# Latent output projection inside the self-attention's block, loads one stage ahead, ScalarE functions in pairs

## What was changed

- The latent projection loses its block. Its matmuls are issued by the self-attention's TensorE program (six tiles ahead of turning the first half, two after), and VectorE adds a tile to X and takes that tile's statistics at once.
- In the self-attention the first queries go to banks of their own, and key rows are evacuated per feature half with a wait each; in the second attention ScalarE takes both halves of the first block.
- The second attention's weights, and its value buffer with zeros and ones already in it (128 x 4352 fp32), are loaded during the first expert stage, after the coefficients of tile 2 and ahead of weight tile 4 and the coefficients of tile 3. The time mixing's weights are loaded, and its constants formed on GpSimd, during the second attention.
- The time mixing projects the first half's keys ahead of turning the second half; the orders of TensorE, ScalarE and VectorE are rearranged, and Ln, Exp and Sigmoid of ScalarE are taken for two units at a time.

```diff
-def latent_attention(nc, sems, X, xnT, ident, M, V, src, raw, s_raw, KV, rope, s_rope):
+def latent_attention(nc, sems, xnT, ident, M, ctx_all, src, raw, s_raw, KV, rope, s_rope):
...
-        s_o, s_x = sem("o"), sem("x")
-        psO = [psS[0], psM]
-        with nc.Block() as block:
-            @block.tensor
-            def _(pe):
...
-                for t in range(TILES):
-                    dve.wait_ge(s_o, t + 1)
-                    dve.tensor_tensor(X[:, t, :], X[:, t, :], psO[t % 2][:, 0:HID], ALU.add).then_inc(s_x, 1)
-def head_attention(nc, sems, name, X, ident, w, s_w, mask_value, latent, loads):
+def head_attention(nc, sems, name, X, ident, w, s_w, mask_value, latent, loads, vblk=None, s_vblk=None, later=None, front=None):
...
-        s_D2, s_vd, s_vz = sem("D2"), sem("vd"), sem("vz")
+        s_D2, s_vd = sem("D2"), sem("vd")
+        s_lo, s_lx = sem("lo"), sem("lx")
+        KEYS_OUT = [[(s_ka, 1), (s_kd, 1)], [(s_ka, 2), (s_kd, 2)]] if shared else [
+            [(s_ka, 1), (s_ka, 2)], [(s_ka, 3), (s_kd, 1)]]
         NV = BATCH // 2
+
+        def query_bank(blk, c):
+
+            return psS[1][c] if shared and blk == 0 else psP[c]
...
-                if not shared:
+                if later is not None:
                     pool.wait_ge(s_c2, 1)
-                    for k in range(2):
-                        last = pool.memset(vblk[64 * k:64 * k + 64, :, :, 2 * DH + k:2 * DH + k + 1], 1.0)
-                    last.then_inc(s_z, 1)
+                    later.constants(pool)
...
+                def latent_out(t):
+
+                    if t >= 2:
+                        pe.wait_ge(s_lx, t - 1)
+                    for pj in range(8):
+                        last = pe.matmul(psS[0][t % 2][:, 0:HID],
+                                         front[0][:, pj, 2 * t:2 * t + 2, :].rearrange("p b s -> p (b s)"),
+                                         front[1][:, pj, :], start=(pj == 0), stop=(pj == 7))
+                    last.then_inc(s_lo, 1)
...
                     for c in range(HC):
                         if blk:
                             pe.wait_ge(s_q, c + 1)
+                            pe.wait_ge(*KEYS_OUT[0][c])
                         product(psP[c], wk, kin, c, blk, s_k)
                     for c in range(HC):
-                        pe.wait_ge(s_kd if c else s_ka, blk + 1)
-                        product(psP[c], wq, qin, c, blk, s_qp)
+                        if blk or not shared:
+                            pe.wait_ge(*KEYS_OUT[blk][c])
+                        product(query_bank(blk, c), wq, qin, c, blk, s_qp)
...
-                for n in ("wk", "wq", "wv", "wo") if shared else ("lat", "wk", "wv"):
-                    pe.wait_ge(s_w[n], 16)
                 if shared:
+                    for t in range(H + 2):
+                        latent_out(t)
                     turned(0)
+                    for t in range(H + 2, TILES):
+                        latent_out(t)
+                    pe.wait_ge(s_w["wk"], 16)
                     pe.wait_ge(s_xa, HC)
                     keys(0)
                 else:
+                    for n in ("lat", "wk", "wv", "wq", "wo"):
+                        pe.wait_ge(s_w[n], 16)
                     keys(0)
-                    for g in range(EARLY):
+                    for g in range(2):
                         latent_values(g)
-                    for n in ("wq", "wo"):
-                        pe.wait_ge(s_w[n], 16)
                     turned(0)
+                    for g in range(2, EARLY):
+                        latent_values(g)
                 turned(1)
+                pe.wait_ge(s_w["wq"], 16)
                 pe.wait_ge(s_xa, HC)
                 queries(0)
                 pe.wait_ge(s_c2, 1)
-                pe.wait_ge(s_z, 1 if shared else 2)
+                pe.wait_ge(s_z, 1)
                 scores(0)
                 pe.wait_ge(s_xa, HC + 1)
                 pe.wait_ge(s_xd, 1)
                 keys(1)
                 scores(1)
                 queries(1)
+                for n in ("wv", "wo"):
+                    pe.wait_ge(s_w[n], 16)
                 if not shared:
                     for g in range(EARLY, NV):
                         if g < EARLY + 2:
...
                 root(0)
                 if not shared:
-                    even_keys(0, 0, 2)
-                root(1)
-                if not shared:
-                    even_keys(0, 2, HPR)
-                for c in range(HC):
-                    token_rows(0, c)
-                if shared:
-                    even_keys(0, 0, HPR)
+                    masked_keys(0, 0)
+                    masked_keys(0, 1)
+                    root(1)
+                    for c in range(HC):
+                        token_rows(0, c)
+                else:
+                    for c in range(HC):
+                        token_rows(0, c)
+                    root(1)
+                    masked_keys(0, 0)
                 token_rows(1, 0)
                 query_rows(0)
-                even_keys(1, 0, HPR)
+                masked_keys(1, 0)
                 exps(0)
                 query_rows(1)
                 exps(1)
                 if not shared:
-                    act.wait_ge(s_z, 2)
...
+                    if step == 1 and later is not None:
+                        later.decay(act)
...
-                def variances(half):
+                def statistics(n):
+
+                    if shared:
+                        dve.wait_ge(s_lo, n + 1)
+                        dve.tensor_tensor(X[:, n, :], X[:, n, :], psS[0][n % 2][:, 0:HID], ALU.add).then_inc(s_lx, 1)
+                        dve.wait_ge(s_lx, n + 1)
+                    return dve.bn_stats(stats[:, n, :], X[:, n, :])
+
+                def variances(half, last):
 
                     T = slice(H * half, H * half + H)
...
 
-                    dve.wait_ge(s_z, 2)
+                    dve.wait_ge(s_vblk, 16)
...
-                variances(0)
+                for n in range(H):
+                    last = statistics(n)
+                variances(0, last)
+                if shared:
+                    last = statistics(H)
                 normalise(0)
-                variances(1)
+                for n in range(H + (1 if shared else 0), TILES):
+                    last = statistics(n)
+                variances(1, last)
                 normalise(1)
                 dve.tensor_copy(identb[:, :], ident[:, :]).then_inc(s_z, 1)
                 if shared:
+                    odd_keys(0)
                     last_rows()
-                odd_keys(0)
-                if not shared:
+                else:
                     for g in range(2):
                         value_rows(g, (0, 1))
...
                 weights(2)
+                if more is not None:
+                    more(sp)
                 for j in range(4, NT):
                     load(j)
...
+class TimeMixer:
...
+    def loads(self, sp):
+
+        sp.dma_start(self.table[:], self.src["tm_cols"]).then_inc(self.s_cols, 16)
+        for n, t, s in zip("kvro", self.w, self.s_w):
+            sp.dma_start(t[:], self.src["tm_w" + n]).then_inc(s, 16)
+        sp.wait_ge(self.s_w[3], 16)
+
+    def decay(self, act):
+
+        act.wait_ge(self.s_cols, 16)
+        act.activation(self.shift[:, 0, :], self.cols["time_decay"][:, :], ACT.Exp).then_inc(self.s_pd, 1)
+
+    def constants(self, pool):
...
+        pool.wait_ge(self.s_cols, 16)
+        for m, n in enumerate(("mix_k", "mix_v", "mix_r")):
+            pool.tensor_copy(self.mixer[:, m, 0, :], cols[n])
+            last = pool.tensor_scalar(self.mixer[:, m, 1, :], cols[n], -1.0, 1.0, ALU.mult, ALU.add)
+        link(last)
+        for m in range(3):
+            pool.wait_ge(self.s_w[m], 16)
+            for back in range(2):
+                for ic in range(HC):
+                    pool.tensor_scalar(self.wm[m][back][:, ic, :], self.w[m][:, ic, :], self.mixer[:, m, back, ic:ic + 1],
+                                       None, ALU.mult).then_inc(self.s_scaled, 1)
+        pool.wait_ge(self.s_pd, 1)
+        pool.tensor_copy(shift[:, 2, :], cols["current_token_weight"])
+        pool.tensor_scalar(shift[:, 3, :], cols["current_token_weight"], -1.0, None, ALU.mult)
+        link(pool.tensor_scalar(shift[:, 1, :], shift[:, 0, :], -1.0, None, ALU.mult))
+        link(pool.tensor_copy(dec[:, :, :], shift[:, 1, :].unsqueeze(2).broadcast_to([P, HC, BLK])))
+        link(pool.memset(dec[:, :, :].rearrange("p c (b t) -> p c b t", t=SEQ)[:, :, :, 0:1], NEG))
...
                 turned(0)
-                turned(1)
-                pe.wait_ge(s_mixed, 4)
                 pe.wait_ge(s_pad, 1)
                 pe.wait_ge(s_xa, 2)
                 for c in range(HC):
                     project(0, 0, c, kr[0][c], s_k)
+                turned(1)
+                project(1, 0, 0, vs[0][0], s_v)
                 pe.wait_ge(s_xa, 3)
                 pe.wait_ge(s_xd, 1)
```

(180 more changed lines are left out.)

66 lines of the change are left out of this document (3 added, 63 removed).

## The program it belongs to

```python
def _L0_xattn_ref(...):
    ...
    ctx_lat = jnp.einsum('bhsd,hkd->bshk', ctx_c, w_kc_kv)
    out = ctx_lat.reshape(b, s, H * K) @ Wo.T
...
def _L0_attn_ref(x, W_q, W_k, W_v, W_o):
    ...
    probs = jax.nn.softmax(scores, axis=-1)
    out = jnp.einsum('bhqk,bkd->bqd', probs, v)
...
def _L1_attn_ref(...):
    x = _layer_norm(hidden_state, ln_w, ln_b)
    sx = jnp.concatenate([jnp.zeros((B, 1, H), x.dtype), x[:, :-1, :]], axis=1)
    xk = sx + mix_k * (x - sx)
    ...
    def step(carry, kv):
        ...
        out = (e_prev * num + e_cur * vt) / (e_prev * den + e_cur)
        dpn = decay + norm
        new_norm = jnp.maximum(dpn, kt)
        e_d = jnp.exp(dpn - new_norm)
        e_k = jnp.exp(kt - new_norm)
        return ((e_d * num + e_k * vt, e_d * den + e_k, new_norm), out)
    ...
    rwkv = jnp.einsum('bth,oh->bto', r * wkv, Wo)
...
x = x + _L0_xattn_ref(_layernorm(x, axis=-1), ctx_512, ...)
x = x + _L0_attn_ref(_layernorm(x, axis=-1), ...)
x = x + _L0_ffn_ref(_layernorm(x, axis=-1), ...)
x = x + _L1_xattn_ref(_layernorm(x, axis=-1), ctx_512, ...)
x = x + _L1_attn_ref(_layernorm(x, axis=-1), ...)
x = x + _L1_ffn_ref(_layernorm(x, axis=-1), ...)
```

## Where the time went without the edit

| what | value |
|---|---|
| time, median of 3 (lowest to highest) | 1473.92 us (1471.55 to 1474.7) |
| profiled execution: its own time, its span | 1471.91 us, 1469.9 us |
| busy share of TensorE / VectorE / ScalarE / GpSimd | 91% / 57% / 49% / 60% |
| 687 to 711 us, first attention up to its scores: TensorE busy, granted clock | 14.48 of 24.00 us, 0.79 |
| 1007 to 1034 us, second attention up to its scores | 20.68 of 27.00 us, 0.62 |
| 1086 to 1107 us, time mixing up to its first scan | 10.04 of 21.00 us, 0.59 |
| 1107 to 1163 us, time mixing: TensorE, VectorE, ScalarE busy | 46.19, 44.95, 39.37 of 56.00 us |
| 1211 to 1470 us, last expert stage: TensorE busy, granted clock | 253.06 of 259.00 us, 1.00 |
| 2048 KB load lw_wq of the first stage, issue to landing | 19.1 us |

### One profiled run, no edit

The page is one execution under the profiler, slowest core; times in us unless marked ns, Lnnn a source line. Parts: engine busy times, 40 slices in busy tenths (PEclk is TensorE's granted clock), DMA queues, the critical chain, the costliest instruction groups (busy, mean ns, idle before and its releaser), DMA issues. The chain is left out here.

```text
span 1469.9 us, 21536 instructions
## 1 busy us (share of the span) xinstructions
PE 1340.5 (91%) x7304; PEld 986.6 (67%) x7304; DVE 843.4 (57%) x1670; ACT 722.1 (49%) x1332; POOL 885.7 (60%) x582
## 2 busy tenths in 40 slices
PE   6699999999999999977868999997959699999998
PEld 5477777776777777646335788884544368888886
DVE  4677777776777777723665333336667863333333
ACT  0467777676677776620424333332536443333332
POOL 1189999999999999970362555553031145555553
PEclk8799999999999999988988899997979799999999
DMA  9000000000000000000001443420000124343341
GB/s 294 25 1 24 23 23 24 23 23 25 23 24 23 24 23 24 0 1 29 1 4 42 126 125 101 125 79 26 1 30 0 45 68 112 104 114 111 106 119 58
DMA packets 48463, 79.19 MB, mean 54 GB/s; under 512 B 3868, under 2 KB 31788, under 8 KB 47952
## 3 DMA queue, kind: packets, MB, share of 16 engines
q1 hardware_dynamic: 48368, 77.98, 18.5%
HBM read 76.58 MB, written 1.38 MB: 53 GB/s over the span
## 5 line engine op out<-in xcount | busy, mean ns | idle before, releaser
L710 DVE TENSOR_REDUCE la_nm<-la_psS 128x1 f32<-128x400 f32 (+1 forms) x512 | 287.6, 573 | 65.6 <-PE la_psS L464 40.7
L541 POOL TENSOR_TENSOR la_PS<-la_PS,la_PT 128x1024 f32<-128x1024 f32 x128 | 303.4, 2370 | 14.5 <-ACT la_PT L649 0.5
L649 ACT ACTIVATE la_PT<-la_psE 128x512 f32<-128x512 f32 x384 | 228.0, 599 | 157.3 <-PE la_psE L488 142.1
L1483 POOL TENSOR_TENSOR f_hlo<-f_h,f_hhi 128x512 fp32r<-128x512 f32 x116 | 150.3, 1297 | 235.2 <-ACT f_hhi L1669 235.2
L1817 DVE TENSOR_TENSOR f_t<-f_psU,f_cw 128x512 f32<-128x512 f32 x104 | 71.9, 692 | 281.0 <-PE f_psU L1543 281.0
L1669 ACT ACTIVATE f_hhi<-f_h 128x512 fp32r<-128x512 f32 x116 | 73.3, 632 | 257.9 <-DVE f_h L1821 239.8
L464 PE MATMUL la_psS<-la_KThi,la_Q 128*128 128x400 f32 (+1 forms) x512 | 178.2, 371 | 8.5 <-DVE la_Q L701 6.5
L500 PE MATMUL la_psV<-la_PT,KV 128*64 128x256 f32 x1536 | 184.5, 383 | 0.0
L487 PE MATMUL la_psE<-la_Q,la_KThi 128*128 128x512 f32 (+1 forms) x416 | 168.4, 405 | 2.3 <-issue 2.3
L488 PE MATMUL la_psE<-la_Qm,la_KTlo 128*128 128x512 f32 (+1 forms) x416 | 165.2, 397 | 0.0
L500 PEld LDWEIGHTS la_psV<-la_PT,KV 128*64 128x64 f32 x1536 | 104.9, 137 | 62.5 <-issue 16.0
(11 more groups left out here) (372 smaller groups left out, 2505.2 us busy)
## 6 DMA issues: line engine op xcount, KB each, us to landing
f_Wraw<-in_f_stream SPq DMA_DIRECT2D x58, 384.0 KB, 4.5
f_cw<-f_combine SPq DMA_DIRECT2D x86, 256.0 KB, 4.0
raw<-in_ctx SPq DMA_DIRECT2D x16, 768.0 KB
lw_wq<-in_wq SPq DMA_DIRECT2D x1, 2048.0 KB, 19.1
lw_wo<-in_woT SPq DMA_DIRECT2D x1, 2048.0 KB, 23.3
f_cw<-f_combine SPq DMA_DIRECT2D x4, 448.0 KB, 3.7
lw_wkcq<-in_wkcqT SPq DMA_DIRECT2D x1, 1536.0 KB, 13.7
f_cw<-f_combine SPq DMA_DIRECT2D x4, 384.0 KB, 3.8
```

The lines of the kernel that those rows point to most:

```text
L541: pool.tensor_tensor(s[:, 1:3, :], s[:, 1:3, :] if n else t[:, 0:2, :], t[:, 2 + 2 * n:4 + 2 * n, :], ALU.add).then_inc(s_add, 1)
L649: act.activation(weights_of(qt, kt), psE[kt % 3][0:rows(kt), :], ACT.Exp).then_inc(s_ex, 1)
L710: dve.tensor_reduce(nm[:, k, c:c + 1], psS[c % 2][:, 0:min(b, KEYS) - a], AX.X, ALU.max).then_inc(s_mx, 1)
L1483: pool.tensor_tensor(hlo[blk][:, :], h[blk][:, :], hhi[blk][:, :].bitcast(F32), ALU.subtract).then_inc(s_hlo, 1)
```

## Timing with the edit

Change in run time: -1.4%.

The changed kernel took 1451.12 us (median of four executions, 1450.09 to 1453.23), the kernel before 1472.74 us in the same comparison (1468.54 to 1474.7). The ratio is 0.9857, with a 95% interval from 0.9834 to 0.9879: 21.6 us less. The profiled execution of the changed kernel took 1450.15 us with a span of 1448.4 us (before 1469.9), at a mean granted clock of 0.957 (before 0.948). Busy time hardly moved (TensorE 1339.9 us after 1340.5, VectorE 837.3 after 843.4), so nearly all of the gain is idle time that went away.

A forecast was written before the change was run, and what follows sets the result against it. The two expert stages were taken as bound by TensorE and keeping their work; gains came from serial stretches where TensorE waits. 11 + 5.5 + 8.5 - 5 = 20 us, so 1454 us, range 1446 to 1463.

The forecast's parts named there:

- First attention: Latent projection's end to first scores: half the statistics and normalising pass under projections 4 to 7; scores about 11 us earlier.
- Second attention: Start of second attention: weights already there start keys about 5 us earlier, zero fill leaves GpSimd; gain 5.5 us.
- Time mixing: First half projected before turning the second: first scan about 1101 us, last residual about 1154 instead of 1163.0; gain 8.5.
- The stall of 5 us in the first expert stage: Expert tile 3's coefficients queue behind about 2.9 MB of early loads, 10 us at 294 GB/s: about 5 us lost.
- The way to slower: Early loads hold the expert stage 18 us or more, GpSimd's constants slow VectorE in second attention: 1478 us; slower 0.03.

## Looking back

### Why the prediction came near, and where it missed

The main cause of the outcome is that three serial gaps on TensorE's path were filled, each by work or a transfer that was there before. With the latent projection put back into its own block, the way to the first attention's scores grew by 9.17 us; with the second attention's weights loaded late, the way to its scores grew by 6.70 us; with time mixing's second half turned before the first half's projection, that stage grew by 5.50 us. The kernel went from 1472.7 to 1451.1 us; 1454 was forecast, with 1446 to 1463 as the range. The forecast took 20 us off in four terms; the traces show 21.5 us less. That the total came within 1.5 us is in part luck, as the points on the stall and on what the sum left out show.

- **First attention, 11 us forecast.** The step was that statistics, normalising and turning of the first half pass under the later projections, and only keys, queries and a copy stay behind the last one. Measured: 10.85 us less (52.74 to 41.89 us), 9.24 us from the last projection to the first scores instead of 23.03. Of this, 9.17 us are the overlap; 1.68 us stayed even without it. Part of the 9.17 is TensorE's clock: the keys' products, which follow the projection at once, ran at 1.00 and took 3.60 us; with the projection in its own block they came after a wait, ran at 0.61 and took 5.88.
- **Second attention, 5.5 us forecast.** Measured: 5.74 us less (24.59 to 18.85 us). The step named three sources: weights already there, no zero fill, turning between value groups. Only the first is borne out as a gain of its own: with the weights late and the other two kept, the stretch took 25.55 us, no better than the 24.59 of before, and from the keys' start to the scores it took 18.59 us after the change and 19.56 before, where kernels with the same code differ by 1.2 us. The keys' start, 5 us earlier by the forecast, came 4.8 us earlier (5.03 to 0.26 us after the stage's statistics).
- **Time mixing, 8.5 us forecast.** Measured: 8.14 us less, 6.25 up to the first scan (5.3 were forecast) and 1.89 after it (3.2 would have been left). With the projection in its own block and with the weights late, this stage's code is the same; there the split was 5.2 and 2.8 us, so the split is not firm, and the sum (69.4 to 69.6 us) is. The step that failed is "afterwards VectorE's own work of some 45 us and the paired Ln and Exp, without four of the table loads": the pairs do not belong in it. With Ln and Exp single again the stage took 0.56 us more, as VectorE has other work during a table load. VectorE's two waits for ScalarE's inverse, 3.86 and 1.60 us, are gone also then; that the new order of VectorE's work removed them is what remains, and was not run alone.
- **The stall of 5 us in the first expert stage.** The mechanism held: tile 3's coefficients took 11.5 us from issue to landing behind 3072 KB of early loads (2.9 MB by the forecast) instead of 6.1, and VectorE waited 6.15 us for them. The size was not settled. In the changed kernel tile 3 came 55.05 us after the stage's start instead of 52.98, that is 2.07 us later, and the stage ended 1.25 us later; in three other kernels with the same loads and the same code in this stage (the projection in its own block, both halves turned first, single functions) it ended 4.66, 1.22 and 3.05 us later, and VectorE waited 8.15, 6.42 and 9.80 us. The rate was not the error: 294 GB/s were assumed, and from 795.25 us, where the early loads begin, to 811.62 us, where tile 3's coefficients had landed, the mean was 313. Taking only the 896 KB of weights out of the queue brought tile 3 to 51.66 us, at 4.79 us of waiting for TensorE and none for a transfer. That is earlier than in the kernel before, where TensorE ran part of this stretch at a granted clock of 0.83 (809.78 to 829.78 us) and here at 1.00; so part of the loads' price may be hidden in that difference.
- **What the sum left out.** It had no term for work that the change does not touch. The rest of the second attention took 1.96 us more and the last expert stage 2.25 us more, the first attention's rest 1.40 us less and the latent context 0.83 us less, 1.98 us more together. The three gains came to 24.7 us where 25 were forecast, and the stall to 1.25 where 5 were; so the total is close because the stall came out 3.75 us smaller in this trace and these 1.98 us stood against it.
- **The way to slower** was that early loads run at the pace of the 2048 KB load of the first stage, 19.1 us to land, and hold the expert stage 18 us. The 2176 KB load landed in 9.6 us, and that stage ended 1.25 us later, 4.66 at most in the kernels with the same loads. It also had GpSimd's constants slow VectorE in the second attention; GpSimd was busy there for 16.82 us instead of 7.44, and VectorE for 46.68 us instead of 51.25.

### What to carry to other kernels

When TensorE waits at the start of a stage, look for independent TensorE work of the stage before that can run while VectorE prepares the first tile; here eight projections hid 9 us of statistics and turning. A load moved a stage ahead is not free: look at which small transfer will queue behind it, and compare that wait with what was waited for before (here the early weights gained 5.3 to 6.7 us and cost 2.5 to 5.9 us in the stage before). Table loads saved on ScalarE count only where another engine waits for that result; first look whether the waiting engine has other work to put in between: here four saved loads of 1.28 us were worth 0.56 us. And before a small difference between two kernels is given a cause, look whether stretches with the same code differ as much.

### What the runs showed of the hardware

Stretches with the same code differed by about 2 us between kernels, with TensorE's granted clock; the first expert stage, with the same early loads, by 3.4 us (238.85 to 242.29). The last expert stage needed 51.31 us to its fourth tile in the kernel before, 51.28 and 51.25 with the projection in its own block and with late weights, but 53.28 in the changed kernel and 53.19 and 53.33 with both halves turned first and with single functions. From 45 to 55 us after the stage's start the clock was 1.00 in the three that needed 51.3 us, and 0.81 to 0.85 in the three others. The changed kernel's TensorE timeline at the place:

```profile
1187.72 1.03 PE L1580 MATMUL f_acc<-f_hlo,f_Whi 128*128 128x512 f32 x2 [1.81 <-POOL f_hlo L1499]
1188.55 0.63 PE L1559 MATMUL f_psG<-f_xhi,f_Whi 128*128 128x512 f32 x1
1188.98 0.63 PE L1559 MATMUL f_psG<-f_xlo,f_Whi 128*128 128x512 f32 x1
...
1191.47 0.39 PE L1559 MATMUL f_psU<-f_xlo,f_Whi 128*128 128x512 f32 x1
1191.71 0.40 PE L1559 MATMUL f_psU<-f_xhi,f_Wlo 128*128 128x512 f32 x1
```

After 1.81 us of waiting for GpSimd the products of 512 columns start 0.43 us apart, the 1.2 GHz level, and from 1191.47 on 0.24 us apart, the 2.4 GHz level. The Trainium skill ("TensorE: Matmul & The Clock Gate", section "Wait — 56ns, not 53.3ns?") gives 426.7 and 215.7 ns from start to start at the two levels for 512 columns; the trace agrees at the lower level (0.43 us) and is a little longer at the higher one (0.23 to 0.24 us). In the kernel before TensorE waited 1.51 us at the same place, and its products went on 0.23 us apart. The length of this wait does not tell the two cases apart: with the projection in its own block TensorE waited as long as in the changed kernel, and its products too went on 0.23 us apart, while with single functions it waited 1.50 us and the clock fell. The line of the former at this place:

```profile
1203.12 0.73 PE L1590 MATMUL f_acc<-f_hlo,f_Whi 128*128 128x512 f32 x2 [1.82 <-POOL f_hlo L1509]
```

The stretches by time, first of the changed kernel and then of the kernel before (window and its length in us, then busy us and counts of TensorE, its weight loads, VectorE, ScalarE and GpSimd, granted clock, share of the transfers, GB/s): the end of the second attention and the place above.

```profile
1053.42:1070.13 16.71, 12.35 (x135) 8.94 (x134) 5.15 (x13) 4.80 (x10) 0.04 (x2) 0.85 0.00 1
1184.55:1194.55 10.00, 8.19 (x29) 6.17 (x28) 3.38 (x3) 2.04 (x4) 6.13 (x4) 0.83 0.50 137
```

```profile
1071.00:1085.74 14.74, 10.67 (x135) 8.16 (x134) 5.16 (x14) 4.80 (x10) 0.04 (x2) 1.00 0.01 2
1208.30:1218.30 10.00, 8.38 (x35) 6.60 (x36) 3.01 (x3) 3.22 (x6) 7.09 (x5) 1.00 0.54 142
```

The same 135 matmuls took 16.71 us at a clock of 0.85 and 14.74 us at 1.00. Why the clock fell in one kernel and not in the other stays open; the runs only show that such differences, about 2 us per place, are as large as the effect of the smaller parts of this change, so that stretches between two marks and the granted clock have to be read beside the medians.
